# Float cross-attention with scores recomputed key by query, on 8 cores: exp in the layout of the value product, normalised outputs, early zeroing, new engine orders

**Profiler page.** One profiled execution on the slowest core, in us unless ns is written; L12 is line 12 of the kernel. 1 busy time (PEld: TensorE's weight loads), 2 busy tenths in 40 slices (PEclk: granted clock), 3 DMA queues, 4 the chain that ended last, 5 costly groups with the idle time before them and its releaser, 6 DMA issues.

```text
span 142.4 us, 2956 instructions; the slowest of 8 cores (138.9 to 143.5 us)
## 1 busy us (share of the span) xinstructions
PE 122.0 (86%) x885; PEld 80.1 (56%) x895; DVE 109.2 (77%) x319; ACT 93.0 (65%) x192; POOL 83.8 (59%) x183
## 2 busy tenths in 40 slices
PE   3795499967968797799889999999998999899992
PEld 1253254534535565566557888547775566677771
DVE  1649978999999999999999974593896997850501
ACT  2233048667659696888879977379786877846160
POOL 2259105777768687879959863448155766940400
PEclk9999959999999999999999999999999999999999
DMA  3899200000000000000000000000000000000011
GB/s 75 212 142 303 72 0 0 2 0 5 0 0 5 0 5 0 0 2 5 0 0 0 5 0 2 0 2 7 0 0 0 5 0 0 0 5 0 0 37 37
DMA packets 3629, 3.30 MB, mean 23 GB/s; under 512 B 491, under 2 KB 2847, under 8 KB 3615
## 3 DMA queue, kind: packets, MB, share of 16 engines
q1 hardware_dynamic: 3039, 2.52, 6.1%
q10 hardware_dynamic: 576, 0.61, 3.0%
HBM read 2.86 MB, written 0.26 MB: 22 GB/s over the span
## 4 chain that ended last, share of the span: by engine, by line
PE 38%; DVE 35%; issue 12%; POOL 5%; ACT 3%; DVEq 0%; POOLq 0%
PE probsT L1453 7%; PE scores_or_hidden L1423 5%; DVE exp L1190 5%; DVE inv_sums_dw L1180 5%; DVE sums L1164 4%; PE prelude L1522 4%; DVE neg_max L1132 4%; PE probsT L1460 4%; PE out L1484 4%; DVE low_qk L1093 3%; PE scores_or_hidden L1501 3%; POOL exp L1011 3%; DVE normed L1084 2%; PE prelude L1388 2%; PE prelude L1377 2%
## 5 line engine op out<-in xcount | busy, mean ns | idle before, releaser
L1011 POOL TENSOR_SCALAR exp<-exp,inv_sums_dw 128x77 f32<-128x77 f32 (+1 forms) x96 | 32.9, 361 | 7.9 <-DVE inv_sums_dw L1180 3.6
L1003 POOL TENSOR_TENSOR half_sums<-exp 128x312 f32<-128x312 f32 (+1 forms) x24 | 23.6, 987 | 17.2 <-ACT exp L1305 11.8
L1453 PE MATMUL probsT<-ident,exp 128*77 128x128 f32 (+1 forms) x192 | 29.0, 279 | 2.7 <-issue 1.1
L1453 PEld LDWEIGHTS probsT<-ident,exp 128*77 128x77 f32 (+1 forms) x192 | 21.6, 145 | 9.7 <-issue 5.7
L1460 PE MATMUL probsT<-zeros,identb 128*128 128x512 bf16 x63 | 20.5, 431 | 3.3 <-DVE head_of_channel L1032 2.3
L1325 ACT ACTIVATE z_intT<-probsT,flip_c 128x512 bf16<-128x512 f32 (+1 forms) x32 | 21.5, 679 | 2.6 <-PE probsT L1453 2.5
L1132 DVE TENSOR_REDUCE neg_max<-scores_or_hidden 128x8 f32<-128x616 f32 (+1 forms) x24 | 22.2, 926 | 0.8 <-PE scores_or_hidden L1423 0.7
L1315 ACT ACTIVATE exp<-exp,inv_sums_dw 128x77 f32<-128x77 f32 (+1 forms) x56 | 17.1, 361 | 4.0 <-DVE inv_sums_dw L1180 2.3
L1423 PE MATMUL scores_or_hidden<-k_by_head,q 32*128 32x308 f32 (+2 forms) x64 | 12.1, 411 | 5.1 <-DVE k_by_head L1106 3.5
L1305 ACT ACTIVATE exp<-scores_or_hidden,c_scores 128x1024 f32<-128x1024 f32 (+1 forms) x16 | 15.1, 942 | 2.0 <-PE scores_or_hidden L1436 2.0
L1436 PE MATMUL scores_or_hidden<-neg_max_parts,identb 128*128 128x512 bf16 (+1 forms) x64 | 13.9, 339 | 1.8 <-DVE neg_max_parts L1146 1.7
(11 more groups left out here) (88 smaller groups left out, 223.2 us busy)
## 6 DMA issues: line engine op xcount, KB each, us to landing
w_att<-in_w_att SPq DMA_DIRECT2D x2, 256.0 KB, 9.9
ff_w<-in_ff_w SPq DMA_DIRECT2D x1, 512.0 KB, 9.9
mlp_w<-in_mlp_w SPq DMA_DIRECT2D x2, 256.0 KB, 9.3
rows<-in_rows ACTq DMA_DIRECT2D x1, 320.0 KB, 8.4
x<-in_x SPq DMA_DIRECT2D x2, 128.0 KB, 3.3
w_att<-in_w_att ACTq DMA_DIRECT2D x1, 256.0 KB, 5.3
ff_w<-in_ff_w SPq DMA_DIRECT2D x1, 256.0 KB, 11.7
out_x<-x SPq DMA_DIRECT2D x2, 128.0 KB, 1.8
```

The costliest lines, as they stand in the source:

```text
L1003: pool.tensor_tensor(halves[:, u.k % 2, :, 0:ne // 2], e[:, :, 0:ne // 2], e[:, :, ne // 2:ne], ALU.add).then_inc(s_half, 1)
L1011: last = pool.tensor_scalar(e, e, rr[:, u.k % 2, h:h + 1], rounding(u), ALU.mult, ALU.add)
L1453: last = pe.transpose(pT[0:u.keys, h * P:(h + 1) * P], E[u.layer > 0][:, u.k % RING, h, 0:u.keys], ident[:, :])
```

**Timings so far.**

| what | value |
|---|---|
| time, median of 3 runs (145.46 to 147.6) | 147.01 us |
| span of the core on the page / slowest core of that execution | 142.4 / 143.5 us |
| busy TensorE, VectorE, ScalarE, GpSimd | 86%, 77%, 65%, 59% |
| chain that ended last: TensorE, VectorE, issue, GpSimd, ScalarE | 38%, 35%, 12%, 5%, 3% |
| filler products (L1460) | 73 weight loads, 20.5 us of TensorE |

**Reference program.**

```python
# first block
h1 = _ln(x, ln1_g, ln1_b)
x = _attn(h1, h1, a1...) + x            # self-attention, quantised
h2 = _ln(x, ln2_g, ln2_b)
x = _attn(h2, context, a2...) + x       # cross-attention, quantised
h3 = _ln(x, ln3_g, ln3_b)
a, g = jnp.split(h3 @ ff_w1 + ff_b1, 2, axis=-1)
x = a * gelu(g) @ ff_w2 + ff_b2 + x
# second block
q = layer_norm(x) @ Wq;  k, v = layer_norm(y) @ Wkv     # float
attn = softmax(einsum('bhmd,bhnd->bhmn', q, k) * SCALE)
x = x + einsum('bhmn,bhnd->bhmd', attn, v) @ Wproj + bproj
h = gelu(layer_norm(x) @ W1 + b1)
x = x + h @ W2 + b2
```

**Change tried.**

- In the float layer the scores are computed as before, but only for the maximum. The maximum goes through a small transpose on TensorE and a copy on ScalarE; then the scores are computed a second time with four heads by 26 keys on the partitions and queries along the row, the transposed maximum is added by a product in the same PSUM bank, and ScalarE's exponential writes them in the layout that the value product takes as weights. Keys 0 to 25, 26 to 51 and 51 to 76 are three blocks; key 51 is masked out of the last one.
- The values carry four columns of ones, which give the sums; the output of a batch is divided by them on VectorE, transposed, and projected. Shift, half sums, scaling, transposes of probabilities and copies go for units 16 to 23.
- Values of the float layer come from a repeated context in three blocks, masked by head on VectorE.
- The value buffers of the quantised layers are zeroed on VectorE ahead of its first input, no longer on GpSimd between its first jobs.
- TensorE's list has 7 `keep` products where it had 73. All four lists have a new order. The buffer for transposed probabilities becomes the third pair of banks of the score buffer.

The diff, cut to its core (the lists are shown at their head only):

```diff
-keep 0 0 0 0 0 0 0
+keep 0
 T a1.0
-keep 0
 proj a1.0
-keep 0 0 0 0 0
 val a1.0
-keep 0 0 0
 T a1.2
 S 0
+keep 0
 proj a1.2
 S 1
-keep 0 0 0
 val a1.2
-fold 0
+fold 0 1
+S 2
+keep 0
...
-NORM = ((2, 2, 4), (3, 1, 4), (0, 4, 4))
+SLOTS = 3
+SPAN = 26
+ROWS4 = QH * SPAN
+STARTS = (0, 26, 51)
+VW = QH * DH + QH
+NORM = ((2, 2, 4), (3, 1, 4))
...
+        nms = sb("neg_max_slots", [P, 2, 20, DH], BF16)
+        nmT = sb("neg_maxT", [P, P], BF16)
...
+        ET = sb("expT", [ROWS4, SLOTS, 2, len(STARTS) * P])
+        rs3 = sb("inv_sums3", [P, 2, H])
+        on3 = sb("out_normed", [P, 2, D])
...
-        S = ctx.enter_context(nc.psum_tensor("scores_or_hidden", [P, 4, 512], F32))
-        pT = ctx.enter_context(nc.psum_tensor("probsT", [P, HU * P], F32))
+        S = ctx.enter_context(nc.psum_tensor("scores_or_hidden", [P, 2 * SLOTS, 512], F32))
+        pT = S[:, 4:6, :].rearrange("p b c -> p (b c)")
...
+            def repeat_keys(job):
+                pool.wait_ge(s_hT, nth(job, any_job))
+                n = hT[:, 0:B * M].rearrange("c (b j) -> c b j", b=B)
+                for m, first in enumerate(STARTS):
+                    last = pool.tensor_scalar(hT4[:, :, m, :, :],
+                                              n[:, :, first:first + SPAN].unsqueeze(2).to_broadcast([P, B, QH, SPAN]),
+                                              1.0, 0.0, ALU.mult, ALU.add)
+                last.then_inc(s_rep, 1)
...
-            def zeros(n):
-                zeroed = vbd[n][:, :, :].rearrange("j q e -> j (q e)")
-                pool.memset(zeroed if n == 2 else zeroed.bitcast(F32), 0.0).then_inc(s_zero, 1)
-                if n == 1:
-                    pool.memset(E[1][:, :, :, M:M + 1], 0.0).then_inc(s_zero, 1)
...
+            dve.memset(nms[:, :, :, :], 0.0).then_inc(s_vzero, 1)
+            for n in range(2):
+                dve.memset(vbd[n][:, :, :].rearrange("j q e -> j (q e)").bitcast(F32), 0.0).then_inc(s_vzero, 1)
+            dve.memset(nm[:, :, :, :], 0.0)
+            dve.memset(ri[:, :, :, :], 0.0)
...
+            def masked_values(job, m):
+                dve.wait_ge(s_vp3, m + 1)
+                dve.wait_ge(s_mask, 2)
+                dve.tensor_tensor(vsel[:, :, :, m, 0:QH * DH].rearrange("j b q (h d) -> j (b q) h d", d=DH),
+                                  pre[0:ROWS4, 0:B * D].rearrange("j (q h d) -> j q h d", h=QH, d=DH),
+                                  vmask[:, m, :].unsqueeze(1).unsqueeze(3).to_broadcast([ROWS4, B * QH, QH, DH]),
+                                  ALU.mult).then_inc(s_vf, 1)
...
+                    dve.tensor_copy(nms[:, u.half, HU * u.half:HU * u.half + 12, 0].rearrange("p (b h) -> p b h", h=QH),
+                                    nm[:, u.k % 2, :, 0:QH]).then_inc(s_hi, 1)
...
-            def shift(u):
-                dve.wait_ge(s_max, u.k + 1)
-                dve.wait_ge(s_pT, 2 * (u.k - RING + 1))
-                bank = 2 * (u.k % 2)
-                dve.tensor_tensor(E[1][:, u.k % RING, :, 0:M].rearrange("p (b h) j -> p b h j", b=2),
-                                  S[:, bank:bank + 2, 0:QH * M].rearrange("p b (h j) -> p b h j", h=QH),
-                                  nm[:, u.k % 2, :].rearrange("p (b h) -> p b h", b=2).unsqueeze(3)
-                                  .to_broadcast([P, 2, QH, M]),
-                                  ALU.add).then_inc(s_shift, 1)
...
-            def copy_expT(u):
-                dve.wait_ge(s_pT, 2 * u.k + 2)
-                dve.wait_ge(s_pv, u.k - 1)
-                dve.tensor_copy(ET[:, u.k % 2, 4 * P:8 * P], pT[0:M, 4 * P:8 * P]).then_inc(s_zd, 1)
...
+            def inverse_sums(u):
+                dve.wait_ge(s_pv, u.k + 1)
+                dve.reciprocal(rs3[:, u.tail % 2, :].rearrange("p (q h) -> p q h", h=QH),
+                               o3[:, :, QH * DH:VW]).then_inc(s_rs, 1)
+            def out_normalised(u):
+                n = float_to(u.k) // 2
+                dve.wait_ge(s_rs, n)
+                wait(dve, s_oTr, n - 2)
+                dve.tensor_tensor(on3[:, u.tail % 2, :].rearrange("p (q h d) -> p q h d", h=QH, d=DH),
+                                  o3[:, :, 0:QH * DH].rearrange("p q (h d) -> p q h d", d=DH),
+                                  rs3[:, u.tail % 2, :].rearrange("p (q h) -> p q h", h=QH).unsqueeze(3)
+                                  .to_broadcast([P, QH, QH, DH]), ALU.mult).then_inc(s_on, 1)
...
+            def max_transposed(u):
+                act.wait_ge(s_nmT, float_to(u.k))
+                half = slice(64 * u.half, 64 * u.half + 64)
+                wait(act, s_ST, float_to(u.k - 2))
+                act.activation(nmT[half, :], nm_ps(u)[half, :], ACT.Copy).then_inc(s_nmE, 1)
...
-                    act.wait_ge(s_shift, float_to(u.k))
-                    act.activation(e, e, ACT.Exp, scale=SCALE).then_inc(s_exp, 1)
+                    act.wait_ge(s_ST, float_to(u.k))
+
+                    if float_to(u.k) > SLOTS:
+                        act.wait_ge(s_pv, u.k - SLOTS + 1)
+                    act.activation(ET[:, u.k % SLOTS, :, :], S[0:ROWS4, bank:bank + 2, 0:len(STARTS) * P],
+                                   ACT.Exp, scale=SCALE).then_inc(s_exp, 1)
...
+            def values_repeated(job, m):
+                nonlocal pre_reader
+                wait(pe, *pre_reader)
+                pe.wait_ge(s_rep, 1)
+                for b in range(B):
+                    last = pe.matmul(pre[0:ROWS4, b * D:(b + 1) * D], hT4[:, b, m, :, :].rearrange("c h j -> c (h j)"), wv[2],
+                                     start=True, stop=True)
+                last.then_inc(s_vp3, 1)
...
+            def max_transpose(u):
+                pe.wait_ge(s_lo, u.k + 1)
+                pe.transpose(nm_ps(u), nms[:, u.half, 0:H, :].rearrange("p h s -> p (h s)"), identb[:, :]).then_inc(s_nmT, 1)
+            def scores_transposed(u):
+                bank = 2 * u.slot
+                pe.wait_ge(s_nmE, float_to(u.k))
+                quads = [slice(32 * (2 * u.half + j), 32 * (2 * u.half + j) + 32) for j in range(2)]
+                for m in range(len(STARTS)):
+                    for j in range(2):
+                        pe.matmul(S[0:ROWS4, bank + j, m * P:(m + 1) * P],
+                                  kblk[quads[j], u.b, m, :, :].rearrange("c h j -> c (h j)"), qs[2][quads[j], u.b, :],
+                                  start=m == 0, stop=False, skip_group_check=True)
+                for j in range(2):
+                    last = pe.matmul(S[0:ROWS4, bank + j, 0:len(STARTS) * P],
+                                     own_colb[quads[j], :, :].rearrange("c h j -> c (h j)"),
+                                     nmT[quads[j], :].unsqueeze(1).to_broadcast([32, len(STARTS), P]),
+                                     start=False, stop=True, skip_group_check=True)
+                last.then_inc(s_ST, 1)
...
+                    for m in range(len(STARTS)):
+                        for j in range(2):
+                            q = 2 * u.half + j
+                            last = pe.matmul(o3[:, q, :], ET[:, u.k % SLOTS, j, m * P:(m + 1) * P], vsel[:, u.b, q, m, :],
+                                             start=m == 0 and u.half == 0 and j == 0, stop=m == len(STARTS) - 1,
+                                             skip_group_check=True)
+                    last.then_inc(s_pv, 1)
...
+            def out_transpose(u):
+                nonlocal pre_reader
+                pe.wait_ge(s_on, float_to(u.k) // 2)
+                wait(pe, *pre_reader)
+                pe.transpose(oF_ps, on3[:, u.tail % 2, :], ident[:, :]).then_inc(s_oTr, 1)
+                pre_reader = (s_oT, u.tail + 1)
+            def project_float(u):
+                nonlocal pre_reader
+                pe.wait_ge(s_oT, u.tail + 1)
+                pe.matmul(oF_ps, oTs[:, u.tail % 2, :], wo[u.layer], start=True, stop=True).then_inc(s_out, 1)
...
```

More of the change, by code:

```diff
@@ L46 @@
            ("L1_xattn_Wq", "L1_xattn_Wkv", "L1_xattn_Wproj"))
-TENSOR_ORDER = """keep 0 0 0 0 0 0 0
+TENSOR_ORDER = """keep 0
 T a1.0
-keep 0
 proj a1.0
-keep 0 0 0 0 0
 val a1.0
-keep 0 0 0
 T a1.2
 S 0
+keep 0
 proj a1.2
 S 1
-keep 0 0 0
 val a1.2
-fold 0
-T c2
-fold 1
-S 2
+fold 0 1
+S 2
+keep 0
+T c2
+keep 0
+S 3
 proj c2
-keep 0 0 0
-val c2
-S 3
+keep 0
 fold 2
 keep 0
+val c2
+keep 0
+S 4
 pT 0 1
-S 4
-fold 3
+fold 3 4
+S 5
 pT 2
 pv 0
-keep 3 3
 pT 3
-fold 4
-S 5
+S 6
 pT 4
 pv 1
-keep 5 5
+pT 5
 projout 0
-S 6
-pT 5
 fold 5
-keep 6 6 6 6
+S 7
 pT 6
+pv 2
+pT 7
 T a2.0
-pv 2
-S 7
+fold 6
 proj a2.0
-pT 7
-fold 6
-keep 8
 pv 3
-keep 8 8 8
 T c3
-pT 8 9
+pT 8
 projout 1
+pT 9
+proj c3
 fold 7
-proj c3
 S 8
+vrep c3.0.0
+S 9
+vrep c3.0.1
 pT 10 11
-val c3
-S 9
+fold 8
+vrep c3.0.2
 pv 4
@@ L124 @@
 S 11
+pv 6
 fold 10
-pv 6 7
+pv 7
+projout 3
 T a2.2
-keep 16 16
-projout 3
+pT 16
 proj a2.2
+pT 17
 fold 11
-pT 16
-keep 17
-pT 17
 S 12
-keep 18
 pT 18
+S 13
+pv 8
 T a2.3
-pv 8
 pT 19
-S 13
 fold 12
@@ L164 @@
 projout 5
```

(402 more changed lines are left out.)

262 lines of the change are left out of this document (129 added, 133 removed).

**Outcome.** The edit cost 12.3% of the run time.

The changed kernel took 164.94 us (median of 4 runs, 163.96 to 165.2) against 146.84 us before: a ratio of 1.123, 95% interval 1.116 to 1.131. It is 18 us slower, and faster was forecast. In this document the medians take all executions of a kernel, and the ratios only those in which neither die lagged behind the other.

What follows compares the result with a forecast made beforehand. It took most of the kernel as a pipeline with VectorE (26.82 of 29.00 us) and TensorE (24.70) both nearly full; 147.0 - 3.3 + 0.8 + 2 - 6.5 = 140.0, leaning to 139.5 us, range 133.5 to 145.5.

Steps and rivals of the forecast that it cites:

- The forecast's sum: Whole kernel: 147.0 - 3.3 + 0.8 + 2 - 6.5 = 140.0 us, from head, quantised stretch and float layer.
- the strongest way to the other side: Quantised stretch: without most fillers TensorE could drop to its lower clock, ending near 151 us; slower had chance 0.07.
- gain 6.5 us: Float layer: shift, sums, scaling and copies leave the other three engines; 6.5 us of the 8 us were counted.
- 8 on the last unit's path: Float layer, last unit's scores to its rows' norm: 17 us before, about fifteen short steps estimated at 9 us after.
- TensorE's work per unit hardly shrinks: Float layer: eight transposes go, six score products and a bias product come, and the value product keeps its weight loads.
- the discount of 1.5 us for the units ahead: Float layer: only 6.5 of 8 us counted, since the units ahead must also clear TensorE.
- The head: Head: key split 4.47 to about 1.2 us, 3.3 us off the chain; zeroing and mask work may return 0.8 us.
- The masked copies: Quantised stretch: three new masked copies of values on VectorE, at 682 ns each, cost about 2 us.
- new orders: Engines' lists: the new orders could win or lose a microsecond or two more.

**Why the prediction was wrong.**

The forecast was 139.5 us (133.5 to 145.5) from 147; the changed kernel took 164.9. The main cause of the 18 us is TensorE's clock. In the changed kernel TensorE runs at half its clock from 117.5 to 152.5 us, in the float layer, where it is the only engine that is full (33.9 of 35 us busy). In one execution with most fillers put back, four cores kept the clock and ended at 146.8 to 147.3 us, and four lost it at one gap and ended at 160.8 to 163.0 us. With eight filler products more, in that gap, all cores kept it and the kernel took 149.8 us instead of 164.8.

Two things make the clock fall, and mending either alone was not enough. One is the float layer's own products. In the changed kernel the clock fell, on all eight cores, 0.8 to 2.9 us before the first idle time at the gap, while TensorE was full. With the eight fillers put into the gap alone it still fell at 110 to 113 us, again with no idle time before it, and the kernel took 160.3 us. The other is the gap near 114 us, where TensorE waits for a projection, a residual and ScalarE's copy of the transposed norm: the old list had fillers there, the new one has none. With fillers between the value products and at the layer's start, but not in the gap, the clock fell 1.3 to 3.2 us after the gap's first idle time, and the kernel took 164.4 us. Exchanging the operands of the narrow value product moved the fall in the same way, from before the gap to behind it, and helped little (162.1 us). Taking the float scores over 128 rows instead of 32 held the clock through the gap with no filler at all, to 136 to 139 us. A shorter dip stood at the layer's start (from 98.7 to 105 us on the page's core); with fillers there and between the value products it was gone. Once fallen at 116 us, the changed kernel's clock rose again only at about 153 us, after the last feed-forward layer's products had begun at 149.

Point by point:

- The forecast's sum had no term for the clock in the float layer, and gave no reason for leaving it out. This is the step that failed. The forecast did name the fall of the clock as the strongest way to the other side, with 7% for a slower kernel, but put it into the quantised stretch, ending near 151 us. There the clock was low for some 10 us and cost about 2 us (81.1 us from the first scores to the first float scores, 79.3 us, fillers included, on a core that kept the clock throughout). The fall that mattered was in the float layer and cost 14 to 16 us (146.8 to 147.3 against 160.8 to 163.0 us). Dropping fillers alone does not do this: the old kernel lost 4% without 66 of its 73 (151.8 us), and the changed kernel, with 7, is 12% slower than the old one.
- The float layer was to gain 6.5 us, of 8 on the last unit's path. The path did get shorter, by 3.7 us: from the last unit's scores to the last float residual it took 15.6 us before (117.03 to 132.65) and 11.9 us on a core that kept the clock, with fillers in it. But there the last unit's scores came 28.8 us after the first float scores, before 24.3, and from the first float scores to the end it took 52.3 us against 50.7. Of these 52.3 us fillers were 7.1 on the chain that ended last. An estimate of what they cost is 4 us: 96 records of the value product would take 10.4 us at 108 ns each, and with the fillers between them took 11.9, and the other fillers were 2.7. That leaves a gain of 2 to 3 us at the full clock, of the 6.5; no run shows it, since none held the clock through the layer without fillers. The forecast itself said that TensorE's work per unit hardly shrinks, and TensorE was busy 33.2 of 35 us from 100 to 135 us on that core, so by this estimate the discount of 1.5 us for the units ahead was too small.
- The head was right: the key split fell from 4.47 to 0.87 us (1.2 expected), the first scores start 2.0 us sooner (2.5 expected).
- The masked copies took 2.0 us of VectorE, as forecast. The quantised stretch lost 3.4 us on the core that kept the clock; the other 1.4 us, new orders among them, were not tried apart.

A price for the new value product stands in the Trainium skill, page "TensorE: Matmul & The Clock Gate", section "LDWEIGHTS (loading the stationary operand)": the load goes by the number of weight columns, by its formula an estimate of 107 ns for 128. The pace in the trace agrees at the full clock (2.60 us for 24 records, 108 ns each) and not at the half one, where each took 209 ns (2.51 us for 12).

What stays open: which property of the float layer's products lets the clock fall (those over 128 rows, which held it longer, also take longer), and whether fewer fillers would hold it. A kernel with the clock held on all cores was not faster than the old one in any run. But fillers in the float layer and in the gap, without the 42 of the head and the quantised stretch, were not tried together: with those of the float layer alone, the one core that kept its clock in an execution of 162.1 us ended at 144.0 us, where the slowest core of the old kernel ended at 142.6 to 145.7.

**What to carry to other kernels.**

When a change makes TensorE the only full engine, first ask at which clock it will run: list its gaps and the shape of its products stretch by stretch, and don't carry the old clock over. A gap that stands beside a fall need not be its start: look which came first, on every core. Fillers placed by someone before you are part of the timing, so a list that drops them has to show that the new work holds the clock without them, on every core, since the slowest counts. And taking work from engines that wait brings little while the full one keeps its own: here an estimated 2 to 3 us of 6.5.

**What the runs showed of the hardware that was not expected.**

With most fillers put back, cores with the same program, two of them with the same busy times to 0.01 us in the 3 us up to that point, parted at one gap, and the spans of the two groups lay at 146.8 to 147.3 and 160.8 to 163.0 us, on both dies. TensorE can also be 97% busy and stay at the half clock for 35 us, and it can lose the full clock while busy all the time: in the changed kernel the clock fell 0.8 to 2.9 us before the first idle time nearby, on all eight cores.

The granted clock is not proof for the start of a trace: up to 35 us the windows of the changed kernel read 1.00, yet its first products run slower than later ones of the same form. Chain of core 5, eight and four folds of 512 columns:

```profile
20.08 3.41 PE scores_or_hidden L1440 x8
...
26.08 1.03 PE scores_or_hidden L1440 x4
```

That is 0.43 us each at first, and 0.26 us each 6 us later. With the head's fillers put back, four of the first eight took 0.88 us, 0.22 us each.
